# Splitting the first load and normalisation of a transformer layer and reordering its first batch

## The chip, the cores and the metric

One Trainium2 chip, one core. The metric is the device time of one launch in microseconds (us), the median of several runs. TensorE (PE) has a weight load (PEld) ahead of each product; VectorE is DVE, ScalarE ACT, GpSimd POOL, SyncE SP. The trace tells all times from the start of the profiled span.

## What is computed

A decoder layer over 8 batches of 128 tokens by 256 channels in float32: self-attention with 16 heads behind a layer norm, then a causal long convolution that takes the place of cross attention, then a dense feed-forward part with routed experts. Cut to what matters here:

```python
Xn = (X - mu) * rsqrt(var + EPS) * ln_g + ln_b
Q, K, V = Xn @ Wq + bq, Xn @ Wk + bk, Xn @ Wv + bv        # 16 heads of 16
A  = softmax(where(causal, Q K^T / 4, -inf));  attn = (A V) @ Wo + bo
x  = layernorm(x + attn)
kv = einsum('bhil,bhjl->bijhl', ctx, ctx)                 # k = v = ctx
y  = causal_convolution(kv, taps) + kv * D                # by FFT in the reference
x  = layernorm(x + einsum('bijhl,bhil->bjhl', y, q = x))
x  = layernorm(x + ffn_with_experts(x))
```

## The kernel before

Every engine has its own instruction stream, written out by hand; semaphores join them. Only the first 27 us and the loop behind them matter here.

**Loads.** SP issues, in this order: `x_sb` of batches 0 and 1 (256 KB, semaphore `loaded_x0`), the weights k, q, v (256 KB each), the first 4 heads of the context `kk` (384 KB), the convolution taps `toep` of heads 0 to 3 (512 KB), the rest of the context (1152 KB), the other six batches of x (768 KB), the output weights, the other taps and the feed-forward inputs (L335 to L354). ACT issues two small ones, `col_sb` (4 KB) and `row_sb` (264 KB).

**Attention of one batch.** The statistics of x are taken on DVE (`variances`, L956), `rstd1` is a power on POOL (L385), DVE writes `xh` (`xhat`, L885), PE transposes it (`x_transpose`, L1215), ACT scales it into `xnT` (`norm_cols`, L599). PE projects keys and queries (8 products each, L1236) into PSUM banks 4 and 5 and values (L1259) into the other half of bank 5. DVE writes `qT` in 4 instructions out of bank 5 (`q_cols`, L900), so that the values of batch 0 wait for it. ACT writes `kT` and the bf16 copies `kT_bf`, `qT_bf`. `scores` (16 mask products, 16 score products) is followed by 4 row maxima on DVE (`row_max`, L916), one transposing product of the maxima (`max_transpose`), its copy `nmT` on ACT (L655), and the transposed scores (`scores_t`, L1298), which begin with minus the maximum and add three split products of keys and queries, with `kT_hi`, `qT_hi` from ACT and `kT_lo`, `qT_lo` from POOL. ACT takes the exponential (`probs`, 4 per batch, L650), POOL zeroes what the causal mask hides (`select`, L448, 4 per batch), PE multiplies by the values (`values`, L1318, 4 per batch), ACT copies the result out of bank 6 (`values_out`) and PE transposes it (`values_transpose`).

**Convolution of one head h.** `conv(h, 0)` is one product (two passes of the array) and `conv(h, 1)` two, of `toep` with `kv`, the products of the context with itself. All go into PSUM bank 7, so each waits until ACT has copied the one before into `Y` (`conv_out`, L661, semaphore `Y_ready`). `skip_weights(g)` (L949) adds D into the taps of four heads on DVE, 4 instructions, and the first convolution of each four heads waits for it.

**Order of batch 0 on PE** (L1376 to L1402): 15 warm-up products of 512 columns, x_transpose(0), 2 more warm-up products, keys, queries and values of batch 0, scores(0), x_transpose(1), conv(0,0), keys and queries of batch 1, max_transpose(0), conv(0,1), scores_t(0), conv(1,0), values projection of batch 1, values(0,0) and (0,1), scores(1), values(0,2) and (0,3), x_transpose(2), conv(1,1). The loop over batches 1 to 6 follows: values_transpose(b-1), conv(2b,0), keys and queries of b+1, and so on, an order that is not touched.

**DVE** (L962 to L981): statistics of batches 0 and 1, the selector constants (`head_sel`, `sel_col`, `sel_row`), xhat(0), xhat(1), q_cols(0), skip_weights(0), v_rows(0), then the maxima. **POOL** (L376 to L444): constants, `rstd1` of both batches, 7 instructions for the mask, further constants, the `kv` products of heads 0 and 1, kT_lo, qT_lo, wv_lo, and then the selects. **ACT** (L666 to L691): as in the diff below.

Of the kernel before, what the change touches and what calls it, by code (L numbers as in the profile page):

```python
# [7 lines left out]
def decoder_layer(nc, x, ctx_in, wq, wk, wv, wo, taps, w_query, keys, down_embed, up_embed, gate_w, up_w, down_w,  # L8
# [22 lines left out]
    B, S, D = x.shape  # L31
# [23 lines left out]
    WARM = 15  # L55
# [4 lines left out]
    with es:  # L60
# [180 lines left out]
        names += ("loaded_x0 loaded_x1 loaded_cols loaded_rows loaded_toep0 loaded_toep1 loaded_toep2 loaded_toep3 "  # L241
# [88 lines left out]
        def _(sp):  # L330
# [4 lines left out]
            sp.dma_start(x_sb[:, 0:2, :], xr[:, 0:2, :]).then_inc(s["loaded_x0"], 16)  # L335
# [32 lines left out]
        def _(pool):  # L368
# [16 lines left out]
            nc.gpsimd.tensor_tensor(rstd1[:, 0:2], var1[:, 0:2], power[:, 0:2], ALU.pow).then_inc(s["rstd1_ready"], 1)  # L385
            link(nc.gpsimd.memset(zeros_bf[:, :], 0.0))
            for r in range(RG):
                nc.gpsimd.affine_select(out=mask_roll[:, r, :], in_=zeros_bf[:, :], compare_op=ALU.is_ge, fill=MASKED,
                                        base=-32 * r, pattern=[[-1, P]], channel_multiplier=1
                                        ).then_inc(s["mask_ready"], 1)  # L390
            pool.wait_ge(s["mask_ready"], RG)
# [61 lines left out]
            def norm_rstd(i):  # L453
                pool.wait_ge(s["var1_ready"], i + 1)
                nc.gpsimd.tensor_tensor(rstd1[:, 2 * i:2 * i + 2], var1[:, 2 * i:2 * i + 2],
                                        power[:, 2 * i:2 * i + 2], ALU.pow).then_inc(s["rstd1_ready"], 1)
# [138 lines left out]
        def _(act):  # L595
# [73 lines left out]
            rounded_queries(0)  # L669
            high_keys(0)  # L670
            high_queries(0)
            norm_cols(1)
            act.wait_ge(s["loaded_wv"], 16)
            nc.scalar.copy(wv_hi[:, :, :], w_sb["v"][:, :, :]).then_inc(s["wv_hi_ready"], 1)
            conv_out(0, 0)
# [3 lines left out]
            conv_out(0, 1)  # L679
            rounded_queries(1)  # L680
            probs(0, 0)
            probs(0, 1)
            conv_out(1, 0)
            probs(0, 2)
            probs(0, 3)
            high_keys(1)
# [180 lines left out]
        def _(dve):  # L867
# [41 lines left out]
            def v_rows(b):  # L909
# [3 lines left out]
                V.tensor_tensor(vext[:, b % 2, :, 0:DH], V_ps.rearrange("p (h e) -> p h e", h=H),  # L913
# [49 lines left out]
            variances(0, 2)  # L963
            dve.wait_ge(s["identity_ready"], 1)
            for e in range(2):
                link(V.tensor_reduce(head_sel[:, e:e + 1],
                                     ident[:, :].rearrange("p (g e i) -> p g e i", g=RG, e=2)[:, :, e, :],
                                     AX.XY, ALU.add))
            link(V.tensor_scalar(head_sel[:, :], head_sel[:, :], float(DH) ** -0.5, None, ALU.mult))
            link(V.tensor_reduce(sel_col[:, :],  # L970
                                 ident[:, :].rearrange("p (r j) -> p j r", r=RG)[:, 0:KC * 2, :], AX.X, ALU.add))
            V.tensor_copy(sel_row[:, :, :], bc(sel_col[:, :], 2, P)).then_inc(s["selector_ready"], 1)
            dve.wait_ge(s["rstd1_ready"], 1)
            xhat(0)
            xhat(1)
            dve.wait_ge(s["loaded_cols"], 16)
            q_cols(0)
            dve.wait_ge(s["identity_ready"], 2)
            dve.wait_ge(s["loaded_rows"], 16)
            skip_weights(0)  # L980
            v_rows(0)  # L981

            for b in range(B - 1):
                for r in range(RG):
                    row_max(b, r)
                if b >= 1:
                    attn_norm(b - 1)
# [11 lines left out]
                if b >= 1:  # L999
                    attn_res(b - 1)  # L1000
                    if b + 2 < B:
                        dve.wait_ge(s["rstd1_ready"], (b + 2) // 2 + 1)
# [3 lines left out]
                if b == 0:  # L1006
                    dve.wait_ge(s["rstd1_ready"], 2)
# [203 lines left out]
        def _(pe):  # L1211
# [34 lines left out]
            def project_queries(b):  # L1246
                if b == 0:
                    pe.wait_ge(s["loaded_wq"], 16)
                else:
# [3 lines left out]
            def project_values(b):  # L1253
                if b == 0:
                    pe.wait_ge(s["loaded_wv"], 16)
                pe.wait_ge(s["qT_ready"], 2 * KC * (b + 1))
                if b < FIRST_SPLIT:
                    for k in range(KC):
                        last = M(V_ps, xnT[:, b % 2, k, :], w_sb["v"][:, k, :], start=(k == 0), stop=(k == KC - 1))  # L1259
# [93 lines left out]
            def conv(h, c):  # L1353

                if h < 2:
                    pe.wait_ge(s["kv0_ready"], KC)
                else:
# [24 lines left out]
            project_queries(0)  # L1382
            project_values(0)
# [3 lines left out]
            x_transpose(1)  # L1387
            conv(0, 0)
            project_keys(1)
            project_queries(1)  # L1390
            max_transpose(0)
            conv(0, 1)
            scores_t(0)
            conv(1, 0)
            project_values(1)
            values(0, 0)
            values(0, 1)
            scores(1)
# [247 lines left out]
```

## Time and profile before

| | us |
|---|---|
| median of 3 runs | 250.67 |
| lowest, highest | 249.35, 250.79 |
| the profiled execution | 250.62 |
| its span in the trace | 248.9 |

The span leaves out 1.7 us around the program. PE is busy for 232.9 us (94% of the span), DVE for 189.4 (76%), POOL for 142.6 (57%), ACT for 125.4 (50%). Busy is not the same as necessary: a row of the timeline merges neighbours (x4 is four instructions), and the ends of products are modelled. "Idle before <- releaser" is the time in which the engine stood still just before the row, and what let it go on.

### The profile page before, as it was taken

The page shows a single profiled execution, that of the slowest core. Times are in us where ns is not written, and L with a number is a line of the kernel's source. Part 1 is how long each engine was busy: PE and PEld are TensorE (multiplying, and loading weights), DVE is VectorE, ACT ScalarE, POOL GpSimd, SP SyncE. Part 2 cuts the span into 40 slices and gives each one's busy share as a digit, 9 for nine tenths or more (in the row PEclk, how much of TensorE's full clock was granted, in tenths as well). Part 3 has the DMA queues.
Part 4 walks back from the last instruction along what each step waited for, and adds up shares of the span by engine and source line. Part 5 has one row for each costly group of instructions (what it writes and reads, how often), then busy time and mean ns, then how long its engine had stood idle before and what let it go on. Part 6 is the DMA issues. An engine that isn't in the chain of part 4 may idle for free.

```text
span 248.9 us, 5616 instructions
## 1 busy us (share of the span) xinstructions
PE 232.9 (94%) x2117; PEld 191.0 (77%) x2117; DVE 189.4 (76%) x474; ACT 125.4 (50%) x297; POOL 142.6 (57%) x213
## 2 busy tenths in 40 slices
PE   7597999999999999999799999999999999999991
PEld 2464777686867675779699978888887889999990
DVE  3486979798789855799779528999999976767654
ACT  2367576858586776545553677433683422111100
POOL 3857476868494959865877891222436663444301
PEclk9999999999999999999989999999999999999997
DMA  6996000000000017430000000000000000000011
GB/s 165 390 350 185 4 3 3 3 3 0 3 3 0 4 38 303 144 111 3 1 0 3 0 4 0 1 0 0 3 1 0 0 3 0 21 24 21 24 40 44
DMA packets 9210, 11.84 MB, mean 48 GB/s; under 512 B 864, under 2 KB 8032, under 8 KB 9184
## 3 DMA queue, kind: packets, MB, share of 16 engines
q1 hardware_dynamic: 8896, 11.21, 13.5%
q10 hardware_dynamic: 288, 0.27, 0.6%
q8 instruction: 17, 0.28, 0.5%
q14 instruction: 9, 0.07, 0.1%
HBM read 10.43 MB, written 1.05 MB: 46 GB/s over the span
## 4 chain that ended last, share of the span: by engine, by line
PE 67%; DVE 11%; POOL 9%; ACT 5%; issue 5%; DMA 1%; POOLq 0%; ACTq 0%; DVEq 0%
PE ps L1226 10%; PE ps L1228 10%; PE ps L1227 10%; PE ps L1366 7%; PE ps L1236 6%; PE ps L1440 5%; PE ps L1329 3%; PE ps L1350 3%; POOL pT L448 2%; PE ps L1313 2%; ACT xnT L606 2%; PE ps L1463 2%; PE ps L1510 1%; PE ps L1572 1%; ACT qT_hi L641 1%
## 5 line engine op out<-in xcount | busy, mean ns | idle before, releaser
L448 POOL TENSOR_SCALAR_AFFINE_SELECT pT<-pT 128x512 f32<-128x512 f32 x32 | 23.7, 765 | 24.9 <-ACT pT L650 24.9
L1366 PE MATMUL ps<-kv,toep 128*128 128x288 f32 x96 | 30.0, 422 | 0.2 <-ACT Y L663 0.2
L573 POOL TENSOR_TENSOR hT_lo<-gs,hT_hi 128x512 fp32r<-128x512 f32 x9 | 12.2, 1355 | 30.3 <-ACT hT_hi L803 30.3
L921 DVE TENSOR_REDUCE negmax<-ps 128x4 bf16<-128x512 f32 x32 | 19.9, 683 | 1.8 <-PE ps L1285 1.8
L663 ACT COPY Y<-ps 128x320 f32<-128x320 f32 x32 | 14.4, 448 | 13.3 <-PE ps L1366 13.2
L650 ACT ACTIVATE pT<-ps 128x512 f32<-128x512 f32 x32 | 17.3, 601 | 4.6 <-PE ps L1313 4.6
L1366 PEld LDWEIGHTS ps<-kv,toep 128*128 128x128 f32 x96 | 16.2, 189 | 4.3 <-issue 1.8
L798 ACT ACTIVATE gs<-ps 128x512 f32<-128x512 f32 x16 | 9.6, 600 | 19.6 <-PE ps L1228 19.6
L568 POOL TENSOR_TENSOR rstd<-var,power 128x1 f32<-128x1 f32 x8 | 4.4, 549 | 25.4 <-DVE var L1180 25.4
L853 ACT CAST cT_hi<-ps 128x512 fp32r<-128x512 f32 x8 | 4.7, 586 | 27.8 <-PE ps L1572 27.8
L1226 PE MATMUL ps<-down_hi,hT_lo 128*128 128x256 f32 x64 | 18.2, 284 | 0.0
L1227 PE MATMUL ps<-down_hi,hT_hi 128*128 128x256 f32 x64 | 18.0, 281 | 0.0
L1228 PE MATMUL ps<-down_lo,hT_hi 128*128 128x256 f32 x64 | 17.9, 279 | 0.0
L1073 DVE TENSOR_TENSOR gs<-ps,gs 128x512 f32<-128x512 f32 x16 | 11.0, 690 | 6.5 <-ACT gs L798 6.3
L1440 PE MATMUL ps<-ident,kk 128*128 128x128 f32 x112 | 14.8, 291 | 0.0
L906 DVE TENSOR_SCALAR qT<-ps,col_sb,head_sel 128x128 f32<-128x128 f32 x32 | 10.9, 402 | 4.7 <-PE ps L1236 4.4
L1440 PEld LDWEIGHTS ps<-ident,kk 128*128 128x128 f32 x112 | 14.3, 208 | 0.1
L896 DVE TENSOR_TENSOR kv<-kk 128x640 f32<-128x640 f32 x14 | 14.0, 1002 | 0.0
L1440 PE MATMUL ps<-ident,kv 128*128 128x128 f32 x112 | 13.4, 276 | 0.1
L1440 PEld LDWEIGHTS ps<-ident,kv 128*128 128x128 f32 x112 | 12.9, 192 | 0.3 <-POOL kv L495 0.3
L1226 PE MATMUL ps<-x2T_hi,gate_lo 128*128 128x512 f32 x32 | 13.0, 407 | 0.0
L1228 PE MATMUL ps<-x2T_lo,gate_hi 128*128 128x512 f32 x32 | 12.7, 397 | 0.0
(218 smaller groups left out, 738.7 us busy)
## 6 DMA issues: line engine op xcount, KB each, us to landing
toep<-in_L_xattn_ssm_kernel SPq DMA_DIRECT2D x4, 512.0 KB, 9.4
kk<-in_ctx SPq DMA_DIRECT2D x1, 1152.0 KB, 9.7
gate_sb<-in_L_ffn_gate_w SPq DMA_DIRECT2D x1, 1024.0 KB, 5.1
up_sb<-in_L_ffn_up_w SPq DMA_DIRECT2D x1, 1024.0 KB, 8.4
down_sb<-in_L_ffn_down_w SPq DMA_DIRECT2D x1, 1024.0 KB, 5.6
out<-y_out SPq DMA_DIRECT2D x8, 128.0 KB, 1.7
x_sb<-in_x SPq DMA_DIRECT2D x1, 768.0 KB, 11.1
deT<-in_L_ffn_down_embed SPq DMA_DIRECT2D x1, 512.0 KB, 7.1
```

What stands on the lines that cost most here:

```text
L448: nc.gpsimd.affine_select(out=pT[:, r, :, :, :].rearrange("p t e q -> p (t e) q"), in_=pT[:, r, :, :, :].rearrange("p t e q -> p (t e) q") ...
L573: nc.gpsimd.tensor_tensor(hT_lo[:, m, 512 * g:512 * (g + 1)], gs[:, u % 3, :], hT_hi[:, m, 512 * g:512 * (g + 1)], ALU.subtract).then_inc( ...
L650: nc.scalar.activation(pT[:, r, :, :, :].rearrange("p t e q -> p (t e q)"), sc_ps[:, r, :], ACT.Exp).then_inc(s["exp_ready"], 1)
L663: nc.scalar.copy(Y[:, c, h, :, :, WR:YW].rearrange("p b d i -> p (b d) i"), conv_ps.rearrange("p (b i) -> p b i", i=HD)).then_inc(s["Y_rea ...
L896: V.tensor_tensor(kv[:, b % 2, c, :, :, :, :].rearrange("p h b d i -> p (h b) d i"), view(src, [[KW, 2 * B], [0, ND], [1, HD]]), view(src, ...
L921: V.tensor_reduce(negmax[:, r, 0:KC * 2], sc_ps[:, r, :].rearrange("p (h k) -> p h k", k=P), AX.X, ALU.max, negate=True).then_inc(s["max_r ...
L1226: M(dst, a_lo, b_hi, start=(start and i == 0), stop=False)
L1227: M(dst, a_hi, b_hi, start=False, stop=False)
L1228: last = M(dst, a_hi, b_lo, start=False, stop=(stop and i == len(terms) - 1))
L1236: last = M(dst[:, c, :], w_sb[w][:, k, cs], xnT[:, b % 2, k, :], start=(k == 0), stop=(k == KC - 1))
L1366: last = M(conv_ps.rearrange("p (b n) -> p b n", n=NPR)[:, :, 0:NU], toep[:, h, d * P:(d + 1) * P], kv[:, h // 2 % 2, k, h % 2, :, :, :].r ...
L1440: last = M(ps[:, 4 + b % 2, c * P:(c + 1) * P], z[b % 2][:, c, t, :, :].rearrange("p h j -> p (h j)"), ident[:, :], start=(t == 0), stop=( ...
```

## The change

On SP batch 0 of x is loaded by itself and batch 1 by a second DMA right behind it. On DVE the variance and xhat of batch 0 come first, then those of batch 1, and the selector constants lie between and behind them; POOL computes `rstd1` of batch 1 behind the first four mask instructions. The values of batch 0 go into bank 7 and no longer wait for `qT`. PE transposes x of batch 1 ahead of the values projection of batch 0, and runs scores_t(0) ahead of conv(0,0) and conv(0,1); values(0,0) and (0,1) come ahead of the values projection of batch 1, and conv(1,0) behind it. The queries of batch 1 wait for `qT` of batch 0 and no longer for its values. ACT follows the same order. skip_weights(0) stands behind the four maxima of batch 0. There are 10 warm-up products in place of 15. The later waits on `rstd1_ready` and `var1_ready` count one more.

```diff
-    WARM = 15
+    WARM = 10
 SP
-            sp.dma_start(x_sb[:, 0:2, :], xr[:, 0:2, :]).then_inc(s["loaded_x0"], 16)
+            sp.dma_start(x_sb[:, 0:1, :], xr[:, 0:1, :]).then_inc(s["loaded_x0"], 16)
+            sp.dma_start(x_sb[:, 1:2, :], xr[:, 1:2, :]).then_inc(s["loaded_x01"], 16)
 POOL
-            nc.gpsimd.tensor_tensor(rstd1[:, 0:2], var1[:, 0:2], power[:, 0:2], ALU.pow).then_inc(s["rstd1_ready"], 1)
+            nc.gpsimd.tensor_tensor(rstd1[:, 0:1], var1[:, 0:1], power[:, 0:1], ALU.pow).then_inc(s["rstd1_ready"], 1)
             link(nc.gpsimd.memset(zeros_bf[:, :], 0.0))
...
+            pool.wait_ge(s["var1_ready"], 2)
+            nc.gpsimd.tensor_tensor(rstd1[:, 1:2], var1[:, 1:2], power[:, 1:2], ALU.pow).then_inc(s["rstd1_ready"], 1)
 ACT
             rounded_queries(0)
+            norm_cols(1)
             high_keys(0)
             high_queries(0)
-            norm_cols(1)
-            act.wait_ge(s["loaded_wv"], 16)
-            nc.scalar.copy(wv_hi[:, :, :], w_sb["v"][:, :, :]).then_inc(s["wv_hi_ready"], 1)
-            conv_out(0, 0)
             k_cols(1)
             max_rows(0)
             rounded_keys(1)
-            conv_out(0, 1)
-            rounded_queries(1)
+            act.wait_ge(s["loaded_wv"], 16)
+            nc.scalar.copy(wv_hi[:, :, :], w_sb["v"][:, :, :]).then_inc(s["wv_hi_ready"], 1)
             probs(0, 0)
             probs(0, 1)
-            conv_out(1, 0)
+            conv_out(0, 0)
             probs(0, 2)
             probs(0, 3)
+            rounded_queries(1)
+            conv_out(0, 1)
+            conv_out(1, 0)
             high_keys(1)
 DVE
-            variances(0, 2)
+            variances(0, 1)
             for e in range(2):
-                link(V.tensor_reduce(head_sel[:, e:e + 1],
+                note(V.tensor_reduce(head_sel[:, e:e + 1],
...
+            dve.wait_ge(s["rstd1_ready"], 1)
+            xhat(0)
+            dve.wait_ge(s["loaded_x01"], 16)
+            variances(1, 2)
             link(V.tensor_scalar(head_sel[:, :], head_sel[:, :], float(DH) ** -0.5, None, ALU.mult))
+            dve.wait_ge(s["rstd1_ready"], 2)
+            xhat(1)
...
-            dve.wait_ge(s["rstd1_ready"], 1)
-            xhat(0)
-            xhat(1)
             q_cols(0)
-            skip_weights(0)
             v_rows(0)
...
+                if b == 0:
+                    dve.wait_ge(s["identity_ready"], 2)
+                    skip_weights(0)
 DVE, v_rows
-                V.tensor_tensor(vext[:, b % 2, :, 0:DH], V_ps.rearrange("p (h e) -> p h e", h=H),
+                src = V_ps if b else ps[:, 7, 0:D]
+                V.tensor_tensor(vext[:, b % 2, :, 0:DH], src.rearrange("p (h e) -> p h e", h=H),
 PE, project_queries
+                elif b == 1:
+                    pe.wait_ge(s["qT_ready"], 2 * KC)
 PE, project_values
-                pe.wait_ge(s["qT_ready"], 2 * KC * (b + 1))
+                else:
+                    pe.wait_ge(s["qT_ready"], 2 * KC * (b + 1))
...
-                        last = M(V_ps, xnT[:, b % 2, k, :], w_sb["v"][:, k, :], start=(k == 0), stop=(k == KC - 1))
+                        last = M(V_ps if b else ps[:, 7, 0:D], xnT[:, b % 2, k, :], w_sb["v"][:, k, :], start=(k == 0), stop=(k == KC - 1))
 PE, conv, for h < 2
                     pe.wait_ge(s["kv0_ready"], KC)
+                    pe.wait_ge(s["values_ready"], 1)
 PE, order
             project_keys(0)
             project_queries(0)
+            x_transpose(1)
             project_values(0)
             scores(0)
-            x_transpose(1)
-            conv(0, 0)
             project_keys(1)
             project_queries(1)
             max_transpose(0)
+            scores_t(0)
+            conv(0, 0)
             conv(0, 1)
-            scores_t(0)
-            conv(1, 0)
-            project_values(1)
             values(0, 0)
             values(0, 1)
+            project_values(1)
+            conv(1, 0)
             scores(1)
```

## Rows read from the trace of the kernel before

**Rows 1.** The page, part 2: busy tenths of TensorE in 40 slices of 6.2 us.
```profile
PE   7597999999999999999799999999999999999991
```

**Rows 2.** Windows: us, busy PE, PEld, DVE, ACT, POOL, then PEclk, DMA share, GB/s.
```profile
12.95:19.40 6.45, 6.04 (x99) 4.52 (x98) 5.21 (x14) 4.12 (x11) 3.15 (x3) 1.00 1.09 349
19.40:26.50 7.10, 5.52 (x80) 3.41 (x81) 5.02 (x10) 5.17 (x12) 6.32 (x10) 1.00 0.45 127
26.50:38.00 11.50, 11.48 (x153) 8.86 (x153) 9.73 (x28) 7.75 (x20) 6.38 (x12) 1.00 0.02 5
```

**Rows 3.** Timeline, opening: start, duration, engine, line, op, out<-in, count, idle before, releaser.
```profile
1.30 0.45 SPq L337 DMA_DIRECT2D w_k<-in_L_attn_Wk  x1
...
3.81 0.43 DVE L882 BATCH_NORM_STATS2 stat<-x_sb 128x6 f32<-128x256 f32 x1 [3.81 <-DMA x_sb<-in_x]
4.27 0.18 DVE L883 BATCH_NORM_AGGREGATE mv<-stat 128x2 f32<-128x6 f32 x1
...
5.02 0.17 DVE L960 TENSOR_SCALAR var<-mv 128x2 f32<-128x2 f32 x1
...
5.34 0.71 POOL L385 TENSOR_TENSOR rstd<-var,power 128x2 f32<-128x2 f32 x1 [3.02 <-DVE var L960]
...
6.40 0.72 DVE L888 TENSOR_SCALAR xh<-x_sb,mv,rstd 128x256 f32<-128x256 f32 x2
...
6.94 0.41 PE L1220 MATMUL ps<-ident,xh 128*128 128x128 f32 x2 [1.04 <-DVE xh L888]
...
7.39 0.81 ACT L606 ACTIVATE xnT<-ps,col_sb 128x128 f32<-128x128 f32 x2 [2.47 <-PE ps L1220]
...
8.25 1.16 PE L1236 MATMUL ps<-xnT,w_k 128*128 128x128 f32 x8 [0.47 <-ACT xnT L606]
```

**Rows 4.** Groups by line and shape on POOL: line, shapes, count, busy us, mean ns, idle.
```profile
L518 POOL TENSOR_TENSOR rstd<-var,power 128x1 f32<-128x1 f32 x8 | 4.4, 551 | 2.4 <-DVE var L1035 2.4
```

**Rows 5.** DMA issues: out<-in, queue, count, KB each, median us from issue to landing.
```profile
x_sb<-in_x SPq DMA_DIRECT2D x1, 256.0 KB, 3.0
w_k<-in_L_attn_Wk SPq DMA_DIRECT2D x1, 256.0 KB, 5.6
...
col_sb<-in_columns ACTq DMA_DIRECT2D x1, 4.0 KB, 2.8
```

**Rows 6.** Timeline, batch 0 from its queries to its row maxima.
```profile
10.42 1.36 DVE L906 TENSOR_SCALAR qT<-ps,col_sb,head_sel 128x128 f32<-128x128 f32 x4 [3.30 <-PE ps L1236]
...
11.81 0.62 ACT L634 CAST qT_bf<-qT 128x512 bf16<-128x512 f32 x1 [1.31 <-DVE qT L906]
...
11.93 1.10 PE L1259 MATMUL ps<-w_v,xnT 128*128 128x256 f32 x4 [1.63 <-DVE qT L906]
...
12.96 0.43 PE L1279 MATMUL ps<-mask_roll,ident_bf 32*32 32x512 bf16 x16
...
13.78 2.48 DVE L921 TENSOR_REDUCE negmax<-ps 128x4 bf16<-128x512 f32 x4 [0.29 <-PE ps L1285]
```

**Rows 7.** Timeline, batch 0 from the transposed maxima to the masked exponentials.
```profile
15.53 1.27 POOL L405 TENSOR_TENSOR wv_lo<-w_v,wv_hi 128x512 fp32r<-128x512 f32 x1 [0.69 <-ACT wv_hi L674]
...
17.21 0.27 ACT L655 CAST nmT<-ps 128x128 bf16<-128x128 f32 x1 [0.40 <-PE ps L1295]
...
18.23 0.40 PE L1306 MATMUL ps<-nmT,sel_row 32*128 32x128 bf16 x16
...
19.44 1.08 ACT L650 ACTIVATE pT<-ps 128x512 f32<-128x512 f32 x2 [0.16 <-PE ps L1313]
...
20.11 3.19 POOL L448 TENSOR_SCALAR_AFFINE_SELECT pT<-pT 128x512 f32<-128x512 f32 x4 [3.32 <-ACT pT L650]
```

**Rows 8.** Groups by line and shape from 12 to 27 us, ACT emptying the convolution bank.
```profile
L663 ACT COPY Y<-ps 128x320 f32<-128x320 f32 x4 | 1.8, 448 | 0.7 <-PE ps L1366 0.7
```

**Rows 9.** Timeline, TensorE weight loads of the warm-up products.
```profile
3.60 0.15 PEld L1374 LDWEIGHTS ps<-ones_bf 128*128 128x128 bf16 x1 [0.27 <-issue]
...
4.01 1.39 PEld L1374 LDWEIGHTS ps<-ones_bf 128*128 128x128 bf16 x7 [0.26 <-issue]
```

More of the change, by code:

```diff
@@ L239, in decoder_layer @@
         names = []
-        names += ("loaded_x0 loaded_x1 loaded_cols loaded_rows loaded_toep0 loaded_toep1 loaded_toep2 loaded_toep3 "
+        names += ("loaded_x0 loaded_x01 loaded_x1 loaded_cols loaded_rows loaded_toep0 loaded_toep1 loaded_toep2 loaded_toep3 "
                   "loaded_ctx0 loaded_ctx1 loaded_wq loaded_wk loaded_wv loaded_wo loaded_wqr loaded_key "
@@ L453, in norm_rstd @@
             def norm_rstd(i):
-                pool.wait_ge(s["var1_ready"], i + 1)
+                pool.wait_ge(s["var1_ready"], i + 2)
                 nc.gpsimd.tensor_tensor(rstd1[:, 2 * i:2 * i + 2], var1[:, 2 * i:2 * i + 2],
@@ L962, in _ @@
             dve.wait_ge(s["loaded_x0"], 16)
-            variances(0, 2)
+            variances(0, 1)
             dve.wait_ge(s["identity_ready"], 1)
             for e in range(2):
-                link(V.tensor_reduce(head_sel[:, e:e + 1],
+                note(V.tensor_reduce(head_sel[:, e:e + 1],
                                      ident[:, :].rearrange("p (g e i) -> p g e i", g=RG, e=2)[:, :, e, :],
                                      AX.XY, ALU.add))
+            dve.wait_ge(s["rstd1_ready"], 1)
+            xhat(0)
+            dve.wait_ge(s["loaded_x01"], 16)
+            variances(1, 2)
+            dve.wait_ge(s["vector_done"], n[0])
             link(V.tensor_scalar(head_sel[:, :], head_sel[:, :], float(DH) ** -0.5, None, ALU.mult))
+            dve.wait_ge(s["rstd1_ready"], 2)
+            xhat(1)
             link(V.tensor_reduce(sel_col[:, :],
@@ L972, in _ @@
             V.tensor_copy(sel_row[:, :, :], bc(sel_col[:, :], 2, P)).then_inc(s["selector_ready"], 1)
-            dve.wait_ge(s["rstd1_ready"], 1)
-            xhat(0)
-            xhat(1)
             dve.wait_ge(s["loaded_cols"], 16)
             q_cols(0)
-            dve.wait_ge(s["identity_ready"], 2)
             dve.wait_ge(s["loaded_rows"], 16)
-            skip_weights(0)
             v_rows(0)
@@ L1001, in _ @@
                     if b + 2 < B:
-                        dve.wait_ge(s["rstd1_ready"], (b + 2) // 2 + 1)
+                        dve.wait_ge(s["rstd1_ready"], (b + 2) // 2 + 2)
                         xhat(b + 2)
@@ L1006, in _ @@
                 if b == 0:
-                    dve.wait_ge(s["rstd1_ready"], 2)
+                    dve.wait_ge(s["rstd1_ready"], 3)
                     xhat(2)
```

## The prediction

> **What bounds the kernel now.** I read the page first, for which engine is full and where. TensorE is at 9 tenths in nearly every slice of 6.2 us; the marked exceptions are the first four slices, up to 25 us [rows 1]. The windows, whose first figures behind the length are the busy times of PE, say the same sharply: from 26.5 to 38 us PE is busy 11.48 of 11.50 us, while from 12.95 to 19.40 it stands still for 0.41 us and from 19.40 to 26.50 for 1.58 [rows 2]. So from 26.5 us on the kernel is bound by the work of PE, in an order the change leaves alone, and I take it that a microsecond won before that point is kept whole to the end. The question is one of the opening: how much earlier does PE reach conv(2,0) and the loop, at 26.50 now?
>
> The timeline then shows what makes up the opening. It is a chain across engines: x lands, DVE takes the statistics of two batches, POOL the power, DVE writes xh 0.35 us after the power has ended because it is busy with the selectors, PE transposes, ACT scales, PE projects the keys at 8.25 [rows 3]. Then DVE writes qT, ACT rounds it by 12.43, but PE is still on the values, which had waited for qT in the same bank, until 13.03; scores(0) start at 12.96 and the maxima at 13.78 [rows 6]. The maxima end at 16.26, the transposed scores are issued at 18.23, the exponentials start at 19.44, the first select at 20.11 [rows 7].
>
> **The part up to the keys.** Of x, 128 KB lie in the first load instead of 256. In this opening 256 KB land 3.0 us after issue and 4 KB land 2.8 after [rows 5]; 128 KB stand between, so I take 2.9: 3.70 for the landing. Bounds: no gain at all (3.8), or as fast as the small one (3.6). The Trainium skill (DMA: Bandwidth & Descriptors, Anatomy of one DMA) fits a fixed 2.0 us plus bytes over 436 KB per us, for the software path; by it the half would save 0.30 us, 0.2 more than I take, which would bring the end of this part 0.2 forward. The two rows differ by 252 KB and 0.2 us, which speaks against so much.
>
> From the landing: DVE starts at 3.72, mean and variance of one batch take 0.64 (3.81 to 4.45), the addition of EPS ends 0.21 after that: 4.57. POOL starts 0.15 later (5.19 to 5.34), at 4.72 [rows 3]. The power of one column takes 0.55 [rows 4] instead of 0.71: 5.27. DVE, which is by then through the two small sums, starts xh at once, say 5.32, and one xh is 0.36 to 0.41 of the pair's 0.72: 5.73. PE starts 0.13 later, as before (6.81 to 6.94), at 5.86, and the keys 1.31 after that (6.94 to 8.25): 7.17 [rows 3]. That is 1.08 earlier. The weights of the keys, issued at 1.30 [rows 3] and landed 5.6 later [rows 5], are there at 6.90 now; the extra DMA puts their issue back by about 0.5 us, so they land between 6.9 and 7.4. I allow 0.15 for it, as the bytes ahead of them stay the same, and keep 0.3 for the range.
>
> **Queries, values, scores.** qT_bf ends 4.18 after the keys start (8.25 to 12.43) [rows 3, 6]: 11.35. In that time PE does keys and queries (2.05, from 8.25 to about 10.3 now, just before qT starts; then 7.17 to 9.2), the transposes of batch 1 (0.41) and the values (1.10): it is free at 10.8. So the value bank takes the values off the path, and scores(0) start at 11.40 instead of 12.96: 1.56 earlier, of which 0.5 is from the bank. xhat(1) is no obstacle: DVE goes from 5.73 through 0.85 of statistics, POOL needs 0.15 + 0.55, DVE 0.41, so it is there at 7.75; POOL's mask comes 0.6 later and was long done. DVE follows at 12.22 and has the maxima at 14.70 [rows 6]. skip_weights (four passes over 128x128, as the four of qT that take 1.36) now lies behind them, to 16.1, under the transposed scores; its cost is nothing as long as no convolution is wanted before 16.1.
>
> norm_cols(1) on ACT (0.81 [rows 3]) runs from 11.35 to 12.16, just inside scores(0); keys and queries of batch 1 fill PE from 12.2 to 14.2. Here is the first new hole: PE waits for the maxima until 14.75, 0.5 us. Product, nmT (0.27) and handoffs take until 15.3. scores_t takes 1.21 to the exponential (18.23 to 19.44) [rows 7]: ACT starts it at 16.5, 2.9 us earlier than now. It passed a convolution of two passes and the hole behind it.
>
> **From there to the loop.** POOL's selects are held not by the exponential but by wv_lo: nmT ends at 15.3, then rounded keys and wv_hi on ACT (about 1.0, by the 0.62 of a copy of 128x512 [rows 6]), then 1.27 of wv_lo [rows 7]: 17.6. The selects run 17.6 to 20.8, instead of 20.11 to 23.30. On PE conv(0,0) ends near 17.1. conv(0,1) uses the same bank and wants conv_out(0,0), which on ACT now stands behind two exponentials (1.08 [rows 7]) and takes 0.45 [rows 8]: 16.5 + 1.08 + 0.45 = 18.1. That is the second hole, 1.05 us, and values(0,0) is queued behind it. Afterwards the selects are ahead of PE: those for (0,1) end at 19.2, all at 20.8, while PE asks for them near 19.3 and 22. The hole that PE had while it waited for selects (20.11 to 23.30 [rows 7]) goes.
>
> The sum for conv(2,0): start of scores(0) 11.40, plus the busy time of the two windows 6.04 + 5.52 = 11.56 [rows 2] less the transposes moved ahead (0.41), plus holes of 0.5 (maxima), 0.3 (nmT), 1.05 (conv_out) and 0.3 (small ones, above all conv_out(1,1), which ACT does behind norm_cols(2)): 24.7. Now it is 26.50: 1.8 earlier. Less 0.15 for the weights: about 1.6. The profiled execution took 250.62, 248.9 of span and 1.7 around it, and it lies on the median of 250.67. 250.62 - 1.6 gives **249.0 us**. Bounds of this case: the weights 0.3 late and holes 0.4 larger, gain 1.0; x at 3.6 and holes 0.4 smaller, gain 2.3: 248.3 to 249.6.
>
> The warm-up ends sooner: seven products at 0.425 and three at 0.2 from 1.06, about 4.65 instead of 5.89. It costs nothing if the clock stays up (below).
>
> **Rivals.**
> *ACT becomes the bound (250.0).* Now ACT works 4.12 + 5.17 = 9.3 of 13.55 us [rows 2]. Between nmT at 15.0 and conv(2,0) nearly all of its 5.17 plus the 1.0 of the two copies and two conv_out fall into 9.7 us, about 7.5 to 8.4 busy. If the four conv_out come 0.25 later each than PE can use them, 1.0 of the gain goes: gain 0.6. For it: conv_out stands behind exponentials twice. Against it: PE has projections to do in between.
> *The selects' lead is passed on whole (248.1).* The selects come 2.5 us earlier (20.11 to 17.6), and behind them POOL's power, xh and the transposes of batch 2, for which PE stood still in part of the 1.58 us [rows 2]. If PE's merged rows hide more overlap than I count, the loop starts 2.5 earlier. Against it: 11.15 us of PE work stand between 11.4 and the loop.
> *The clock falls: slower (252.0).* The warm-up's weight loads come 0.43 apart up to 4.0 and 0.2 apart behind it [rows 9]: 512 columns in each, so 1.2 GHz and then 2.4, though the granted clock reads 1.00 in the windows [rows 2]. With ten products PE stops at 4.65 and idles 1.2 us to 5.86, where it idled 1.04 [rows 3]. If the clock is low again, or not yet up, keys and queries take 2.05 more, transposes and scores about 0.9 more: 3.0 against 1.6 won, 1.4 slower. It decides from about 1.6 us of such work, that is if the low level lasts from the keys to the queries' end. Against it: in the execution shown the clock rose at the eighth product, before the ten are through, and the idle time grows by 0.2 only. The Trainium skill (TensorE: Matmul & The Clock Gate, Part 1) has the low level as the default, which activity lifts, at a moment that shifts from run to run; no run here shows the shift yet.
>
> **Chances.** Forecast 0.57, ACT 0.20, selects 0.15, clock 0.08. A measurement of this kernel can tell about 1%, 2.5 us. Faster by more takes the upper part of the selects' case and a sliver of mine: 0.15. Slower by more is the clock's case: 0.08, nearly all. The rest, 0.77, is within 1%. The range leaves out the clock and the edge of the selects: 247.9 to 250.6.
>
> **What the profile after would show.** Keys at 7.2 (if near 7.5, with a wait on the DMA of w_k, the weights were late); xh of batch 0 at 5.3; scores(0) at 11.4 and no wait of the values for qT; maxima from 12.2; exponentials from 16.5; selects from 17.6, released by wv_lo; a hole of 1.0 us on PE ahead of conv(0,1), released by ACT's Y; conv(2,0) near 24.8, and behind it a loop at the old pace. The prediction is wrong if products around 6 to 11 us take double their time, if the loop's first turn gives back what the opening won, or if PE waits for Y more than about 1.5 us before conv(2,0).

## The result

The changed kernel takes 247.33 us (median of 11 executions, 246.90 to 248.94), the kernel before, run beside it, 249.35 us (11 executions, 249.04 to 250.79). The ratio is 0.9915 with a 95% interval of 0.9893 to 0.9937: 2.0 us or 0.85% faster. That is within 1%, which was the likeliest of the three outcomes forecast, but 247.33 lies below the range of 247.9 to 250.6. The forecast of 249.0 is 1.7 us too high: 1.3 of that is the base from which the gain was taken, 0.4 the gain itself (1.6 forecast, 2.0 measured).

Both kernels' executions fall into two groups, which the mean granted TensorE clock of each tells apart. Over 111 executions of the kernel before that ran beside the experiments, 81 had a mean clock of 0.993 or more and a median of 249.2 us, 30 had 0.987 to 0.990 and 250.7 us. Of the changed kernel's 11, eight have 0.994 to 0.997 and a median of 247.25, three have 0.989 and 248.5. So the change brings 2.0 us in the lower group and 2.1 in the upper. Four executions of the experiments, at 253.4 to 253.8 us (one of e3, one of e14, two of e15), are of a slower state of the chip and are left out below.

The page of the changed kernel, parts 1 and 2:

```profile
span 245.8 us, 5611 instructions
PE 230.3 (94%) x2112; PEld 189.1 (77%) x2112; DVE 190.8 (78%) x475; ACT 125.2 (51%) x297; POOL 144.2 (59%) x214
...
PE   7669999999999999999799999999999999999991
...
PEclk9999999999999999999999999999999999999997
```

PE is full behind the third slice now, where it was full behind the fourth [rows 1]. The opening, from its timeline (start, duration, engine, line, op, out<-in, count, idle before, releaser):

```profile
1.06 3.87 PE L1387 MATMUL ps<-ones_bf 128*128 128x512 bf16 x10 [1.06 <-POOL ones_bf L377]
...
2.97 0.43 DVE L885 BATCH_NORM_STATS2 stat<-x_sb 128x6 f32<-128x256 f32 x1 [2.97 <-DMA x_sb<-in_x]
...
3.19 1.28 ACT L609 ACT_TABLE_LOAD   x1 [3.19 <-DMA col_sb<-in_columns]
...
5.11 0.41 PE L1229 MATMUL ps<-ident,xh 128*128 128x128 f32 x2 [0.17 <-DVE xh L891]
...
5.55 0.81 ACT L609 ACTIVATE xnT<-ps,col_sb 128x128 f32<-128x128 f32 x2 [1.08 <-PE ps L1229]
...
7.21 1.13 PE L1245 MATMUL ps<-xnT,w_k 128*128 128x128 f32 x8 [1.26 <-DMA w_k<-in_L_attn_Wk]
...
11.46 0.44 PE L1291 MATMUL ps<-mask_roll,ident_bf 32*32 32x512 bf16 x16 [1.04 <-issue]
...
12.29 2.48 DVE L925 TENSOR_REDUCE negmax<-ps 128x4 bf16<-128x512 f32 x4 [1.25 <-PE ps L1297]
...
15.42 0.40 PE L1318 MATMUL ps<-nmT,sel_row 32*128 32x128 bf16 x16 [0.36 <-ACT nmT L658]
...
16.64 1.09 ACT L653 ACTIVATE pT<-ps 128x512 f32<-128x512 f32 x2 [0.45 <-PE ps L1325]
...
17.49 3.65 POOL L451 TENSOR_SCALAR_AFFINE_SELECT pT<-pT 128x512 f32<-128x512 f32 x4
...
18.20 1.21 PE L1379 MATMUL ps<-kv,toep 128*128 128x288 f32 x4 [0.93 <-ACT Y L666]
...
24.77 0.72 PE L1379 MATMUL ps<-kv,toep 128*128 128x288 f32 x2 [0.19 <-ACT Y L666]
```

POOL's selects start when `wv_lo` is done:

```profile
16.26 1.27 POOL L408 TENSOR_TENSOR wv_lo<-w_v,wv_hi 128x512 fp32r<-128x512 f32 x1 [1.86 <-ACT wv_hi L680]
```

Against [rows 3, 6, 7]: DVE starts on x 0.84 us earlier (3.81 to 2.97), the transposes 1.83, the keys 1.04, scores(0) 1.50, the maxima 1.49, the exponentials 2.80, the selects 2.62. The last row is conv(2,0), ahead of the loop: 24.77, where the window boundary of 26.50 stood [rows 2], so 1.7 us earlier. The same distance is still there at the transposes of cross batch 2, far behind the loop: 121.04 against 122.70, 1.66 us. Both kernels wait there, before:

```profile
122.70 0.41 PE L1453 MATMUL ps<-ident,xb_sb 128*128 128x128 f32 x2 [1.71 <-ACT x2T_hi L734]
```

and changed:

```profile
121.04 0.41 PE L1466 MATMUL ps<-ident,xb_sb 128*128 128x128 f32 x2 [1.71 <-ACT x2T_hi L737]
```

The two profiled executions differ by more, 250.62 to 247.51, 3.1 us. The rest is in windows that the prediction had not opened. Of the kernel before (columns as in [rows 2]; the third figure from the end is the granted clock):

```profile
120.00:122.00 2.00, 1.00 (x9) 0.81 (x8) 0.88 (x3) 0.60 (x2) 2.00 (x4) 1.00 0.01 4
122.00:124.00 2.00, 1.24 (x7) 1.06 (x8) 1.97 (x4) 1.93 (x9) 1.31 (x3) 0.86 0.00 0
124.00:126.00 2.00, 2.00 (x11) 2.00 (x10) 1.93 (x6) 1.95 (x8) 1.91 (x3) 0.50 0.00 0
126.00:128.00 2.00, 2.00 (x17) 2.00 (x16) 1.56 (x4) 0.68 (x2) 1.61 (x3) 0.79 0.00 0
```

and of the changed kernel:

```profile
120.00:122.00 2.00, 0.90 (x6) 0.72 (x7) 1.76 (x4) 1.95 (x8) 1.36 (x3) 1.00 0.00 0
122.00:124.00 2.00, 2.00 (x20) 2.00 (x19) 1.90 (x6) 1.93 (x7) 1.95 (x3) 1.00 0.00 0
```

Behind the hole of PE in the kernel before the granted clock falls to 0.50, 1.2 GHz, and 11 products are done in 2 us instead of 20. The profile on which the prediction rests is of the upper group (mean clock 0.988); that of the changed kernel is of the lower (0.995).

### The profile page after: what moved, and what is told of

It reads as the page before. It is cut to its first block, busy times and chain, and to the rows that moved or that the text cites. A ratio compares the mean times of both kernels' runs of the same rounds, so it can differ in the third digit from the quotient of the medians.

```text
span 245.8 us, 5611 instructions
## 1 busy us (share of the span) xinstructions
PE 230.3 (94%) x2112; PEld 189.1 (77%) x2112; DVE 190.8 (78%) x475; ACT 125.2 (51%) x297; POOL 144.2 (59%) x214
## 3 DMA queue, kind: packets, MB, share of 16 engines
HBM read 10.43 MB, written 1.05 MB: 47 GB/s over the span
## 4 chain that ended last, share of the span: by engine, by line
PE 68%; DVE 10%; POOL 7%; issue 6%; ACT 5%; DMA 2%; SPq 0%; POOLq 0%; ACTq 0%; DVEq 0%
PE ps L1236 10%; PE ps L1237 10%; PE ps L1235 10%; PE ps L1379 7%; PE ps L1245 6%; PE ps L1453 5%; PE ps L1341 3%; PE ps L1362 3%; PE ps L1325 2%; DMA w_k<-in_L_attn_Wk 2%; ACT xnT L609 2%; PE ps L1476 2%; PE ps L1523 1%; PE ps L1585 1%; ACT qT_hi L644 1%
## 5 line engine op out<-in xcount | busy, mean ns | idle before, releaser
L1453 PE MATMUL ps<-ident,kk 128*128 128x128 f32 x112 | 13.6, 276 | 0.0
L1453 PEld LDWEIGHTS ps<-ident,kk 128*128 128x128 f32 x112 | 13.0, 192 | 0.1
L1237 PE MATMUL ps<-x2T_lo,up_hi 128*128 128x512 f32 x32 | 12.7, 396 | 0.0
```

Source lines behind the costliest of these rows:

```text
L1237: last = M(dst, a_hi, b_lo, start=False, stop=(stop and i == len(terms) - 1))
L1453: last = M(ps[:, 4 + b % 2, c * P:(c + 1) * P], z[b % 2][:, c, t, :, :].rearrange("p h j -> p (h j)"), ident[:, :], start=(t == 0), stop=( ...
```

## The experiments

Every kernel was timed in up to five rounds beside the kernel before. "Lower" and "upper" are the medians of the executions with a mean clock from 0.992 up and below it, with their numbers; for the kernel before they are 249.2 and 250.7. The ratio takes the executions of both groups, so it also moves with their shares. The mean clock does not say where the clock was low: in the traces of e4 and e14 it was low in the opening and not near 123 us, so their two columns are not the groups of the other kernels.

| kernel | lower | upper | ratio to before, 95% interval |
|---|---|---|---|
| the change | 247.25 (8) | 248.5 (3) | 0.9915 [0.9893, 0.9937] |
| e3, split alone | 248.7 (8) | 250.7 (3) | 0.9994 [0.9966, 1.0022] |
| e4, order and 10 warm-up products | 248.8 (4) | 249.6 (8) | 1.0008 [0.9976, 1.0040] |
| e10, order alone | 248.5 (8) | 249.9 (4) | 0.9977 [0.9955, 1.0000] |
| e15, bank alone | 248.8 (7) | 250.2 (3) | 0.9978 [0.9953, 1.0004] |
| e14, 10 warm-up products alone | 250.2 (5) | 250.8 (6) | 1.0025 [0.9996, 1.0054] |
| e1, change with 15 | 248.1 (9) | 250.0 (3) | 0.9958 [0.9929, 0.9987] |
| e2, change with none | 249.0 (7) | 250.0 (5) | 0.9997 [0.9973, 1.0021] |
| e6, keys first | 247.05 (3) | 248.3 (6) | 0.9936 [0.9914, 0.9959] |
| e5, hole filled | 247.0 (3) | 248.4 (7) | 0.9949 [0.9929, 0.9970] |
| e8, power early | 247.6 (4) | 249.2 (8) | 0.9961 [0.9936, 0.9987] |
| e11, power and copies early | 247.1 (5) | 248.8 (7) | 0.9941 [0.9915, 0.9966] |
| e12, e5 + e6 + e11 | 246.3 (4) | 247.9 (2) | 0.9872 [0.9836, 0.9908] |
| e13, change, late hole warmed | 247.2 (6) | none | 0.9893 [0.9862, 0.9924] |
| e18, before, late hole warmed | 249.2 (12) | none | 0.9962 [0.9945, 0.9980] |
| e16, e5 + e6 + e13 | 246.5 (5) | none | 0.9847 [0.9819, 0.9876] |
| e17, e12, late holes warmed | 246.2 (5) | none | 0.9841 [0.9813, 0.9869] |

**The parts of the change.** First the split by itself, in the kernel before. The edit takes the change's lines for SP, POOL and DVE that have to do with `loaded_x01`, `variances` and `rstd1`, and leaves `skip_weights(0)` and all of PE and ACT alone.

> The kernel before with the split alone: x of batch 0 in its own load, its statistics, power and xhat first, everything else in the order of before, 15 warm-up products. Theory: keys at 7.3 instead of 8.25, and nothing behind them gives it back: gain 0.9 us against the kernel before. Rival (a wait behind takes it back: skip_weights waiting for the taps at about 11 us ahead of the maxima): gain under 0.3 us.

Lower group 248.7: 0.5 us, not 0.9; over all executions nothing that can be told. PE's timeline (columns as above) says why:

```profile
1.06 5.51 PE L1381 MATMUL ps<-ones_bf 128*128 128x512 bf16 x15 [1.06 <-POOL ones_bf L377]
6.41 0.38 PE L1227 MATMUL ps<-ident,xh 128*128 128x128 f32 x2
...
7.69 1.16 PE L1243 MATMUL ps<-xnT,w_k 128*128 128x128 f32 x8 [0.47 <-ACT xnT L609]
...
23.92 0.44 PE L1227 MATMUL ps<-ident,xh 128*128 128x128 f32 x2 [0.59 <-DVE xh L891]
```

xh was ready at 5.0, but the 15 warm-up products kept PE until 6.4 and the transposes came behind them. So the keys start 0.56 us earlier than in [rows 3], and that is passed on to conv(2,0), which starts at 25.96. The last row is the wait for xh of batch 2, which is as long as in the kernel before, where it ends at 24.48.

The order without the split, first with the 10 products of the change, then with 15. The edit is the change with its lines for SP, POOL and the two variances undone.

> The changed kernel with the split undone: x of batches 0 and 1 in one load and normalised together; the value bank, the order of PE, ACT and DVE and 10 warm-up products as changed. Theory: keys at 8.25, scores(0) 4.2 later at 12.5 instead of 12.96, then the new order: gain 0.9 to 1.0 us against before, the rest of 2.0. Rival (the order only makes holes: the wait for Y ahead of conv(0,1) costs what it wins): no gain.

Overall no gain. Two of the 12 executions took 248.35 us with a clock of 0.996; seven of the others lie 1.0 to 1.3 above, three lie 3 above. In the trace PE waits for xh with its warm-up over, and the granted clock falls behind that:

```profile
6.89 0.41 PE L1222 MATMUL ps<-ident,xh 128*128 128x128 f32 x2 [1.38 <-DVE xh L888]
```

```profile
8.00:10.00 2.00, 1.80 (x11) 1.81 (x12) 0.00 (x0) 0.39 (x2) 1.66 (x7) 0.71 1.10 380
10.00:12.00 2.00, 2.00 (x10) 1.98 (x10) 0.46 (x2) 0.79 (x3) 2.00 (x2) 0.50 1.04 410
```

```diff
-    WARM = 10
+    WARM = 15
```

> As the run with the order alone, but with the 15 warm-up products of before, so that PE stands still for 1 us and not for 1.9 us before the transposes of batch 0. Theory (the order is worth about 0.8 us and the clock took it back: products of 128 columns went from 275 ns to twice that from 8.4 to 12.3 us of that trace): no such stretch, 248.3 us, 0.8 below the kernel before. Rival (the order itself is worth nothing): 249.1 us.

Lower group 248.5, 0.7 us below the kernel before, and no fall of the clock in the opening of its trace: keys at 8.34, scores(0) at 12.63, conv(2,0) at 25.95. The first theory holds.

The bank by itself, with the waits that it needs:

```diff
-                V.tensor_tensor(vext[:, b % 2, :, 0:DH], V_ps.rearrange("p (h e) -> p h e", h=H),
+                src = V_ps if b else ps[:, 7, 0:D]
+                V.tensor_tensor(vext[:, b % 2, :, 0:DH], src.rearrange("p (h e) -> p h e", h=H),
...
-                pe.wait_ge(s["qT_ready"], 2 * KC * (b + 1))
+                else:
+                    pe.wait_ge(s["qT_ready"], 2 * KC * (b + 1))
```

> The kernel before with only the value bank changed: the values of batch 0 go into bank 7 and do not wait for qT. Theory (the prediction's term): scores(0) start at 12.5 instead of 12.96, 0.5 us earlier, and keep it: 248.7 us in the lower group. Rival (POOL's low parts, the selects or another wait behind give it back): 249.1 us.

```profile
10.01 1.03 PE L1263 MATMUL ps<-w_v,xnT 128*128 128x256 f32 x4
12.41 0.44 PE L1283 MATMUL ps<-mask_roll,ident_bf 32*32 32x512 bf16 x16 [1.37 <-issue]
```

The values stand behind the queries without a wait, and scores(0) start 0.55 us earlier than in [rows 6]. But 0.13 of that is not the bank: the keys start at 8.12 in this trace and at 8.25 in [rows 3], and x lands as much earlier. From the keys to scores(0) it is 4.29 us instead of 4.71, 0.42 less. Lower group 248.8, 0.4 below the kernel before: the term of 0.5 is about right, and kept.

**The warm-up.** The prediction had costed its shortening at nothing. Three kernels test that: the change with 15 products, the change with none, and the kernel before with 10.

```diff
-    WARM = 10
+    WARM = 15
```

> The changed kernel with 15 warm-up products as before. Theory (the keys wait for their weights, not for PE): the warm-up would end near 5.9 us instead of 4.9, so the transposes of batch 0 move from 5.11 to about 5.9, xnT to about 7.15, and the keys stay at 7.2 because w_k lands then: no change against the changed kernel, 247.3 us (within 0.3). Rival (the shorter warm-up is itself part of the gain): keys at about 8.0, 248.1 us.

The rival was right: lower group 248.1, 0.9 us above the change (two of its nine executions lie at 247.3). The warm-up runs until almost 7 us in this trace, and the transposes come 1.7 us late (6.82 against 5.11), more than the wait for the key weights can hide:

```profile
1.06 5.92 PE L1387 MATMUL ps<-ones_bf 128*128 128x512 bf16 x15 [1.06 <-POOL ones_bf L377]
6.82 0.38 PE L1229 MATMUL ps<-ident,xh 128*128 128x128 f32 x2
...
8.10 1.16 PE L1245 MATMUL ps<-xnT,w_k 128*128 128x128 f32 x8 [0.47 <-ACT xnT L609]
```

In [rows 9] the weight loads came 0.2 us apart from 4.0 on. Here they stay 0.43 apart to the 14th:

```profile
5.73 0.15 PEld L1387 LDWEIGHTS ps<-ones_bf 128*128 128x128 bf16 x1 [0.28 <-issue]
6.16 0.33 PEld L1387 LDWEIGHTS ps<-ones_bf 128*128 128x128 bf16 x2 [0.28 <-issue]
```

So the moment at which TensorE goes from 1.2 to 2.4 GHz differs between executions by more than 2 us, and 15 products take 4.8 to 5.9 us. Of the six traces with 15 products that of [rows 9] has the earliest rise; the others have it at about 4.8, 5.3, 6.0, 6.1 and 6.2.

```diff
-    WARM = 10
+    WARM = 0
```

> The changed kernel without the 10 opening warm-up products (the two behind the first transposes stay). Rival from the prediction (the clock decides): with nothing to lift it the clock is at the low level through keys and queries, products of 128 columns take double their 275 ns, and the time is 250 to 251 us, 3 above the changed kernel. If the warm-up does nothing for the path: 247.3 us.

1.7 us above the change in the lower group instead of 3. The keys take 2.05 us instead of 1.13 and the queries 1.91 instead of 1.06, but in this trace w_k lands late enough to release them at 7.44:

```profile
7.44 2.05 PE L1245 MATMUL ps<-xnT,w_k 128*128 128x128 f32 x8 [0.84 <-DMA w_k<-in_L_attn_Wk]
```

```diff
-    WARM = 15
+    WARM = 10
```

> The kernel before with 10 warm-up products in place of 15, nothing else. Theory (the length of the warm-up pays only with the split): its transposes wait for xh at 6.9 us, so nothing is gained, and PE stands still for 1.9 us; as in the run with the order alone the clock falls between 8 and 12 us in most executions, which costs 1.2 us: 250.2 us. Rival (10 are as good as 15 everywhere): 249.2 us.

As expected: two of 11 executions lie at 249.2, like the kernel before, and nine at 250.2 or above. The median, 250.4, is 1.1 us above the lower group of before; the ratio alone, whose interval includes 1, would not show it, since the kernel before has its own upper group. The timeline and two windows:

```profile
7.01 0.41 PE L1220 MATMUL ps<-ident,xh 128*128 128x128 f32 x2 [1.94 <-DVE xh L888]
8.32 2.08 PE L1236 MATMUL ps<-xnT,w_k 128*128 128x128 f32 x8 [0.47 <-ACT xnT L606]
```

```profile
8.00:10.00 2.00, 1.68 (x8) 1.69 (x9) 0.00 (x0) 0.26 (x1) 1.45 (x8) 0.50 1.10 385
10.00:12.00 2.00, 1.79 (x10) 1.60 (x9) 0.09 (x1) 1.03 (x3) 2.00 (x2) 0.67 1.02 408
```

PE stands still for 1.94 us and the clock is at 0.50 right behind. The same edit makes this kernel 1.1 us slower in most executions and the changed one 0.9 us faster. With the split xh is there 1.8 us earlier, about when ten products end.

**What is left in the opening.** In the changed kernel xnT is ready at 6.36 and the keys wait for w_k until 7.21.

```diff
-            for n, w in (("k", wk), ("q", wq), ("v", wv)):
+            for n, w in (("q", wq), ("v", wv)):
...
+            sp.dma_start(row_sb[:, :], rows.partition_broadcast(P)).then_inc(s["loaded_rows"], 16)
...
-            act.dma_start(row_sb[:, :], rows.partition_broadcast(P)).then_inc(s["loaded_rows"], 16)
+            act.dma_start(w_sb["k"][:, :, :], wk.rearrange("(c p) n -> p c n", p=P)).then_inc(s["loaded_wk"], 16)
```

> The changed kernel with the key weights issued from ACT's queue right behind the columns, and the rows, which are wanted only at 10.6 us, moved to SP behind the value weights. In the changed kernel xnT is there at 6.36 and the keys start at 7.21, released by the load of w_k. Theory: keys at 6.4 and 0.8 us less in all, 246.5 us. Rival (the chain behind is held by other loads, the context at 9.6 us above all, through POOL's products and the low parts of keys and queries): under 0.4 us.

Lower group 247.05, 0.2 us lower, from three executions and less than the scatter of the change's own lower group (246.9 to 247.5). In this trace the ten warm-up products run to 5.5, all at the slow pace, and hold the transposes; the keys start at 6.74, no longer released by a load but by ACT:

```profile
1.06 4.45 PE L1388 MATMUL ps<-ones_bf 128*128 128x512 bf16 x10 [1.06 <-POOL ones_bf L378]
5.30 0.54 PE L1230 MATMUL ps<-ident,xh 128*128 128x128 f32 x2
...
6.74 1.16 PE L1246 MATMUL ps<-xnT,w_k 128*128 128x128 f32 x8 [0.47 <-ACT xnT L610]
```

The wait for w_k had hidden the warm-up; neither theory had named it. That is not so in every execution: e13 below, whose opening is that of the change, has its keys at 6.84 without this edit. Then the hole of 0.93 us ahead of conv(0,1):

```diff
             conv(0, 0)
+            project_values(1)
             conv(0, 1)
             values(0, 0)
             values(0, 1)
-            project_values(1)
             conv(1, 0)
```

> The changed kernel with the values projection of batch 1 between conv(0,0) and conv(0,1), where PE stands still for 0.93 us for Y. Theory: the hole is filled, and since the selects end at 21.14 and xh of batch 2 at 22.24, 0.5 us of 0.9 remain: 246.8 us. Rival (ACT sets the pace from the exponentials to the loop, as in the prediction's first rival): no gain, 247.3 us.

Lower group 247.0, 0.25 us lower, again from three executions and within the scatter. The trace tells more: from scores(0) to conv(2,0) it takes 12.88 us (11.25 to 24.13) instead of 13.31, so the filling is worth 0.43 of the 0.5 expected. The hole is gone (the projection ends where conv(0,1) starts, at 18.0), and part of it comes back at the transposes of batch 2, which wait for xh and so for the selects and POOL's power:

```profile
22.09 0.44 PE L1229 MATMUL ps<-ident,xh 128*128 128x128 f32 x2 [0.24 <-DVE xh L891]
```

**The late hole and the clock.** Both kernels have a hole of 1.71 us at the transposes of cross batch 2, right ahead of the fall of the clock. Three ways to treat it. First POOL's part:

```diff
             wide_low(2)
+            cross_rstd(2)
             wide_low(3)
             for b in range(2, B):
-                cross_rstd(b)
+                if b > 2:
+                    cross_rstd(b)
```

> The changed kernel, and on POOL the power of cross batch 2 between the low parts of the third and fourth weight piece instead of behind both. In the changed kernel PE stands still for 1.7 us to 121.0 us, and in the kernel before to 122.7 us, right ahead of the stretch with a granted clock of 0.5. Theory: the hole shrinks to about 0.5 us, gain 1.2 us, 246.1 us, and the executions with a mean clock of 0.989 disappear or get rare. Rival (the fall of the clock has nothing to do with that hole): the gain is 1.2 us but a quarter of the executions still lie 1.4 us higher.

A miss: the hole grew.

```profile
121.12 0.41 PE L1468 MATMUL ps<-ident,xb_sb 128*128 128x128 f32 x2 [2.22 <-ACT x2T_hi L739]
```

As before the edit, it is ended not by DVE's result but by ACT's copies of batch 1, which in ACT's queue stand behind a weight piece that waits for POOL's fourth low part, now later. Eight of 12 executions are in the upper group. So ACT's queue was changed too:

```diff
+                if b == 2:
+                    x2_cols(b - 1)
                 for i in wide_at(b):
                     wide_high(i)
-                x2_cols(b - 1)
+                if b > 2:
+                    x2_cols(b - 1)
```

> The changed kernel with the power of cross batch 2 between the two weight pieces on POOL, as in the last try, and on ACT the copies of x2T for batch 1 ahead of the fifth weight piece. In the last try the hole grew from 1.71 to 2.22 us and was released by those copies, which stood behind a weight piece that waited for POOL. Theory: with both moved, PE's hole at 119.3 to 121.0 us falls to about 0.4, gain 1.3 us, 246.0 us, and executions with a mean clock of 0.989 get rare. Rival (the fall of the clock has another cause): the lower times fall by 1.3 us, but as many executions as before stay 1.4 us above them.

```profile
120.21 0.44 PE L1471 MATMUL ps<-ident,xb_sb 128*128 128x128 f32 x2 [1.08 <-DVE xb_sb L1053]
121.27 0.68 PE L1481 MATMUL ps<-pT,wqr_sb 128*128 128x128 f32 x4 [0.62 <-ACT qm L760]
```

The hole is not closed but cut in two, 1.08 and 0.62 us, with 1.70 in all as before: the next product waits for `route_cols(0)`, which still stands behind the weight piece. 247.1 in the lower group where 246.0 had been expected, and seven of 12 in the upper. A hole moved is no hole removed. The last way leaves it as long as it is and fills it:

```diff
                 cross_sum(b, 1)
+                if b == 3:
+                    pe.wait_ge(s["queries_ready"], 15)
+                    keep_warm(7, 0)
                 x2_transpose(b - 1)
```

> The changed kernel with 7 products of 512 columns, whose result nobody reads, in PE's hole of 1.7 us ahead of the transposes of cross batch 2; nothing else moves. Theory (standing still there is what makes the clock fall some microseconds later, in some executions): no execution with a mean clock of 0.989 and the second group of times, 1.3 us above the first, is gone; the first group stays at 247.3 us. Rival (the hole is innocent): 2 to 4 of 10 executions still in the upper group.

> The kernel before with 7 products of 512 columns, whose result nobody reads, in PE's hole of 1.7 us at 121.0 to 122.7 us. Theory (that hole makes the clock fall in some executions, which costs 1.4 us): all executions in the lower group, 249.1 us, none near 250.6. Rival: a fifth of them or more still near 250.6.

e18 is the same edit in the kernel before, where the stretch now reads:

```profile
120.98 1.67 PE L1374 MATMUL ps<-ones_bf 128*128 128x512 bf16 x7
122.85 0.41 PE L1453 MATMUL ps<-ident,xb_sb 128*128 128x128 f32 x2 [0.20 <-ACT x2T_hi L734]
```

The upper group is gone: 6 of 6 executions of the changed kernel between 247.05 and 247.39, 12 of 12 of the kernel before between 249.19 and 249.37, where 11 of the 23 run beside them without the products were in the upper. The lower group has not moved, since the products run where PE would have waited. That standing still there makes the clock fall, in some executions, is shown by e18; six executions of e13 alone would be few against three of 11.

**Together.** The fastest combinations of these edits:

> The changed kernel with all that helped: key weights from ACT's queue, the values projection of batch 1 in the hole ahead of conv(0,1), and the hole near 120 us closed as in the run beside it. Theory: the gains add where each removes a wait of PE: 0.4 + 0.4 + 1.3 us below 247.3, so 245.2 us, and nearly all executions in one group. Rival (the loop or the selects give back what the opening wins): 245.8 to 246 us, no better than closing the hole alone.

> The changed kernel with the key weights from ACT's queue, the values projection of batch 1 ahead of conv(0,1), and the hole near 120 us left as long as it is but filled with 7 products. Theory: keys and filling add up to 0.7 us below the changed kernel's lower group, and no execution in the upper group: 246.5 us. Rival (they do not add): 247.0 us.

> The combination that had its lower group at 246.3 us, with 4 products in the hole of 1.1 us ahead of the transposes of cross batch 2 and 2 in the hole of 0.6 us behind them. Theory: its lower group alone is left, 246.3 us. Rival (six products fit less well than seven did, and PE is late for what follows): 246.6 us, or again executions 1.4 us higher.

e12 missed: 245.2 us were expected, its lower group is at 246.3, and two of its six executions are in the upper, since the late hole was not closed. e16 is at 246.5, 0.7 below e13 with no execution of either in the range of the other, so keys and filling together are clear of the scatter that hides each alone. e17, which has four products in the first part of the cut hole and two in the second, is at 246.2 us; neither has one in the upper group. e17 is the fastest version found, with a ratio of 0.9841 [0.9813, 0.9869]: 1.6% below the kernel before, and 0.4% below the lower group of the change.

## Why the prediction was right or wrong

**The step that failed is the base.** "The profiled execution took 250.62 ... and it lies on the median of 250.67." Two of the three times shown and the profile belong to the upper group, which holds about a quarter of the executions. The trace said so twice: a mean clock of 0.988, and one 8 in the clock's row of the slices:

```profile
PEclk9999999999999999999989999999999999999997
```

The windows that the prediction shows end at 38 us, with a clock of 1.00 in each. From the median of the kernel before beside the change, 249.35, the same gain would have given 247.75; from the lower group, 247.6, 0.3 from the measured median. The mechanism, an opening that ends earlier and a loop that keeps it, was right; the term that was mis-sized is the base, 250.62 where 249.35 was measured. e18 shows that the group belongs to PE's hole near 121 us and not to anything that the change touches.

**The path up to the keys: 7.17 forecast, 7.21 measured, by luck.** Two errors cancel. "128 KB stand between, so I take 2.9": x landed 2.1 us after issue, not 2.9, and DVE started 0.84 us earlier where the sum had 0.1. The columns, taken as the floor, landed 0.44 us earlier as well (ACT's table load 3.63 to 3.19 in the two timelines). Their 2.8 was no fixed cost: they take 2.3 or 2.4 us in all traces with the split, and 2.7 to 2.9 in five of the six without; the sixth, e14, has 2.4, so whether the larger transfer beside them is the cause stays open. The other error is the weights: allowed for with 0.15, they ended the wait, 1.26 us of PE ahead of the keys. What x won beyond 0.1 us was lost to w_k. By the fit of the Trainium skill (DMA: Bandwidth & Descriptors, Anatomy of one DMA), made for the software path, half the bytes would have saved 0.30 us, an estimate; the traces show 0.84, so it was nearer than 0.1 and still too small.

The match holds for this one trace only. e11 and e13, which differ from the change far behind the opening alone, have their keys at 7.16 and 6.84. In e13:

```profile
6.84 1.17 PE L1245 MATMUL ps<-xnT,w_k 128*128 128x128 f32 x8
...
24.43 0.72 PE L1379 MATMUL ps<-kv,toep 128*128 128x288 f32 x2 [0.19 <-ACT Y L666]
```

**Bank, scores, maxima: right.** 11.40, 12.22 and 14.70 forecast, 11.46, 12.29 and 14.77 measured; the bank's term of 0.5 is 0.4 by itself (e15). They follow the keys at the distance forecast, so what is luck in the keys is luck here too.

**The new holes: right in place and size.** Before the maxima 0.5 forecast, 0.61 measured; nmT 0.3 and 0.36; ahead of conv(0,1) 1.05 and 0.93, released by ACT's Y. The selects began at 17.49 behind wv_lo, forecast at 17.6; conv(2,0) at 24.77, forecast 24.7 before the allowance. From the keys to conv(2,0) the sum has 17.53 us, and the traces of the change, e1, e6, e8, e10, e11 and e13 have 17.56 to 17.61; before it was 18.26.

**The warm-up: the step costed at nothing is 0.9 us.** "It costs nothing if the clock stays up" looked at the clock alone and did not ask what the 15 products would have held up. The trace before had its transposes at 6.94, one microsecond behind the warm-up's end at 5.89; the new ones were forecast at 5.86, before that end, and in executions in which the clock rises late the end is near 7. e1 shows it. Split (0.5, e3) and order with bank (0.7, e10) add up: e1, which has both with 15 products, gains 1.1. The shorter warm-up does not: by itself it costs 1.1 (e14), with the split it gives 0.9, and the whole is 2.0.

**The retention: right.** 1.73 us at conv(2,0), 1.66 at 121 us. The lower groups differ by 0.3 us more than that, and other traces show where it comes from: the opening differs from one execution to the next. e18 has the opening of before and starts conv(2,0) at 26.61, against 26.51 in the trace before; e8, e11 and e13 have that of the change and start it at 24.43, 24.73 and 24.43, against 24.77. The means are 1.97 us apart, as the lower groups are. So the gain behind the keys, 0.7 us, was forecast right, and the 0.4 us that the forecast lacks lie ahead of them.

**The rivals.** ACT as the bound did not come true: PE's wait for Y ahead of conv(0,1) is 0.93 us, within the 1.05 of the sum, and filling it and bringing the keys forward gave 0.7 together (e16). The selects' lead of 2.6 us was not passed on. The clock did not fall in the opening of the changed kernel's trace, although PE stood still for 1.26 us ahead of the keys, but it did in e4 and e14, by the mechanism described, once PE had stood still for 1.4 to 1.9 us. Its price was put at 3.0 us and was 1.0 to 1.5. What spoke against it, that the clock rose at the eighth product, was the luck of one trace: in six of the eleven traces with ten products all ten go at the slow pace. With the split that did no harm: keys and queries went at the fast pace in each of those traces. The rise is at about 4.0 us in [rows 9] and 6.2 us in e1. The Trainium skill (TensorE: Matmul & The Clock Gate, Part 1) says that it comes at a moment that varies from run to run; the traces agree.

## What to carry to other kernels

Before a profile serves as the base of a sum, look at the granted clock over the whole span and at the mean clock of each execution: one stretch at half clock costs 1.4 us here, and the whole change brings 2.0. Warm-up products have two costs, too few of them let the clock fall and too many hold up the first real product, so their number belongs to the moment at which the data come. A hole that can't be removed can be filled with products whose result nobody reads, if the clock falls behind it; cutting it in two did not help here. And a start time that one trace shows is one draw: the traces of one opening differ by 0.3 us.

## What the runs showed of the hardware

The clock can fall about a microsecond behind a hole of 1.7 us on an otherwise full engine, stay at 0.50 for some 3 us and cost 1.4 us. In the kernel before it did so, by the mean clock, in 30 of 111 executions, from 6 of 35 in one set of runs to 11 of 23 in another; in the change in 3 of 11, and in e5 and e6, where the hole ends at 120.3 and 120.4 us instead of 121.0, in 13 of 19. Why the share differs is not settled. A transfer of 128 KB issued first landed after 2.1 us where 256 KB took 3.0; DVE started on it at 2.91 to 3.08 us in the twelve traces with the split and at 3.68 to 3.90 in the six without.
